# Mixture of experts: tokens sorted in three groups of 512, 1024 and 512 in place of two of 1024

### What does this kernel compute?

```python
scores = jax.nn.sigmoid(xt.astype(jnp.float32) @ gate_w.T)      # 2048 tokens, 16 experts
biased = scores + gate_b
_, idx = lax.top_k(biased, TOPK)                                # TOPK = 4
w = jnp.take_along_axis(scores, idx, axis=-1)
w = w / jnp.sum(w, axis=-1, keepdims=True)
w = w * ROUTE_SCALE
comb = jnp.zeros((T, N_EXPERTS), jnp.float32)
comb = comb.at[jnp.arange(T)[:, None], idx].add(w)

def expert_body(y, args):
    w13_e, w2_e, c_e = args
    h = _silu_and_mul(xt @ w13_e.T)
    return (y + c_e[:, None] * (h @ w2_e.T), None)
y, _ = lax.scan(expert_body, jnp.zeros_like(xt), (w13, w2, comb.T))
y = y + _silu_and_mul(xt @ w13_s.T) @ w2_s.T                    # the shared expert
```

### What does the change do?

The group sizes become a list, (4, 8, 4) tiles of tokens. Each group has slots for its own worst case: 32, 48 and 32 tiles, 112 together. The shared tiles of groups 0 and 1 (12) now stand ahead of the routed ones, those of group 2 (4) behind. Mixes of group 0 come every 10 items during group 1, those of group 1 every 3 items during group 2, those of group 2 after the last item. Statistics and norms of all groups are still computed first, then routing, group by group; TensorE starts its items when the last group has its places. The two buffers of cleared rows become three, with 14 MB in place of 12.

```diff
+MOE_GROUPS = (4, 8, 4)
...
-    GROUPS = NB
-    PER = T * TOP // P + EXPERTS
-    RT = GROUPS * PER
+    ALL = NB * TILES
+    SIZES = MOE_GROUPS
+    GROUPS = len(SIZES)
+    FIRST = [sum(SIZES[:g]) for g in range(GROUPS)]
+    PER = [n * TOP + EXPERTS for n in SIZES]
+    BEFORE = [sum(PER[:g]) for g in range(GROUPS)]
+    MOST = max(SIZES)
+    RT = sum(PER)
+    EARLY = FIRST[GROUPS - 1]
...
-    ITEMS = [("shared", i) for i in range(TILES)] + [("routed", k) for k in range(RT)] + \
-            [("shared", TILES + i) for i in range(TILES)]
+    ITEMS = [("shared", i) for i in range(EARLY)] + [("routed", k) for k in range(RT)] + \
+            [("shared", i) for i in range(EARLY, ALL)]
...
-    MIX_AT = {TILES + PER + 5 * i + 10: i for i in range(TILES)}
+    MIX_AT = {}
+    for g in range(GROUPS - 1):
+        for i in range(SIZES[g]):
+            MIX_AT[EARLY + BEFORE[g + 1] + 6 + (i + 1) * (PER[g + 1] - 8) // SIZES[g]] = FIRST[g] + i
...
             def load(k):
-                if k % PER == 0:
-                    sp.wait_ge(scattered[k // PER], 16 * TILES * TOP)
+                g, at = slots_of(k)
+                if at == 0:
+                    sp.wait_ge(scattered[g], 16 * SIZES[g] * TOP)
...
-            for i in range(GROUPS * TILES):
-                g, r = i // TILES, i % GATHERS
-                if i % TILES == 0:
+            for i in range(ALL):
+                g, r = group_of(i), i % GATHERS
+                if i == FIRST[g]:
                     for q in range(STORES):
-                        pool.wait_ge(stored[q], 16 * (g + 1) * PER // STORES)
+                        pool.wait_ge(stored[q], 16 * (BEFORE[g] + PER[g]) // STORES)
...
-            route(0)
-            count(0)
-            route(1)
-            count(1)
-            pe.wait_ge(s["xT_ready"], GROUPS * TILES // 2)
+            for g in range(GROUPS):
+                route(g)
+                count(g)
+            pe.wait_ge(s["xT_ready"], ALL // 2)
...
-            select(0)
-            lay_out(0)
-            select(1)
-            lay_out(1)
+            for g in range(GROUPS):
+                select(g)
+                lay_out(g)
...
-            for i in range(TILES, GROUPS * TILES):
+            for i in range(FIRST[GROUPS - 1], ALL):
                 mix(i)
```

More of the change, by code:

```diff
@@ L2256, in moe_stage, with group_of, slots_of @@
     ROUTE_SCALE = 2.5
-    GROUPS = NB
-    PER = T * TOP // P + EXPERTS
-    RT = GROUPS * PER
+    ALL = NB * TILES
[7 more added lines that the diff above has]
+    EARLY = FIRST[GROUPS - 1]
     LOADS, STORES, GATHERS = 4, 4, 4
-    assert INTER == P and x_rows[0].shape[0] == PER * P and PER == 48 and TILES == 8
-    ITEMS = [("shared", i) for i in range(TILES)] + [("routed", k) for k in range(RT)] + \
-            [("shared", TILES + i) for i in range(TILES)]
+    assert INTER == P and sum(SIZES) == ALL and MOST <= 8 and all(n % 2 == 0 for n in SIZES)
+    ITEMS = [("shared", i) for i in range(EARLY)] + [("routed", k) for k in range(RT)] + \
+            [("shared", i) for i in range(EARLY, ALL)]
     N = len(ITEMS)
-    MIX_AT = {TILES + PER + 5 * i + 10: i for i in range(TILES)}
+    def group_of(i):
+        return max(g for g in range(GROUPS) if FIRST[g] <= i)
+    def slots_of(k):
+        g = max(g for g in range(GROUPS) if BEFORE[g] <= k)
+        return g, k - BEFORE[g]
+    MIX_AT = {}
+    for g in range(GROUPS - 1):
+        for i in range(SIZES[g]):
+            MIX_AT[EARLY + BEFORE[g + 1] + 6 + (i + 1) * (PER[g + 1] - 8) // SIZES[g]] = FIRST[g] + i
     with ExitStack() as ctx:
@@ L2278, in moe_stage @@
         order = sb("order", [P, 2, P])
-        row = sb("row", [P, EXPERTS * EXPERTS + TILES + PER])
+        row = sb("row", [P, EXPERTS * EXPERTS + 8 + 48])
         lower = row[:, 0:EXPERTS * EXPERTS].rearrange("p (e f) -> p e f", e=EXPERTS)
-        fulls = row[:, EXPERTS * EXPERTS:EXPERTS * EXPERTS + TILES]
-        number = row[0:1, EXPERTS * EXPERTS + TILES:EXPERTS * EXPERTS + TILES + PER]
+        fulls = row[:, EXPERTS * EXPERTS:EXPERTS * EXPERTS + 8]
+        number = row[0:1, EXPERTS * EXPERTS + 8:EXPERTS * EXPERTS + 8 + 48]
@@ L2283, in moe_stage @@
         gate_w = sb("gate_w", [P, KC, EXPERTS])
         gate_b = sb("gate_b", [P, EXPERTS])
[L2285 to L2288, removed]
+        minus_half = sb("minus_half", [P, MOST])
+        h3 = sb("h3", [P, ALL, D])
+        xn = sb("xn", [P, ALL, D])
+        xT = sb("xT", [P, ALL, KC, P])
         def group(name, shape, dt=F32):
-            return [sb(f"{name}{g}", [P] + shape, dt) for g in range(GROUPS)]
@@ L2293, in moe_stage @@
[L2293 to L2307, removed]
@@ L2308, in moe_stage @@
-        below = [sb(f"below{g}", [1, PER, EXPERTS]) for g in range(GROUPS)]
-        expert_f = [sb(f"expert_f{g}", [1, PER]) for g in range(GROUPS)]
-        expert = [sb(f"expert{g}", [1, PER], mybir.dt.int32) for g in range(GROUPS)]
+            return [sb(f"{name}{g}", [P] + shape(SIZES[g]), dt) for g in range(GROUPS)]
+        stats, mv = group("stats", lambda n: [n, 6]), group("mv", lambda n: [n, 2])
+        ve, rstd = group("ve", lambda n: [n]), group("rstd", lambda n: [n])
+        scores, biased = group("scores", lambda n: [n, EXPERTS]), group("biased", lambda n: [n, SLOTS])
@@ new lines, in moe_stage @@
+        best, chosen = group("best", lambda n: [n, WIDE]), group("chosen", lambda n: [n, WIDE])
+        marked, taken = group("marked", lambda n: [n, SLOTS]), group("taken", lambda n: [n, EXPERTS])
+        weights, total = group("weights", lambda n: [n, EXPERTS]), group("total", lambda n: [n])
+        comb = group("comb", lambda n: [n, EXPERTS])
+        ahead = group("ahead", lambda n: [n + 1, EXPERTS])
+        over, tiles_of = group("over", lambda n: [EXPERTS, n]), group("tiles_of", lambda n: [EXPERTS])
@@ new lines, in moe_stage @@
+        part, base = group("part", lambda n: [EXPERTS, EXPERTS]), group("base", lambda n: [EXPERTS])
+        until = group("until", lambda n: [EXPERTS])
+        place = group("place", lambda n: [n, EXPERTS])
+        own = group("own", lambda n: [n, WIDE])
+        slot_of = group("slot_of", lambda n: [n, TOP], mybir.dt.int32)
+        same, weight = group("same", lambda n: [n, TOP, EXPERTS]), group("weight", lambda n: [n, TOP])
+        below = [sb(f"below{g}", [1, PER[g], EXPERTS]) for g in range(GROUPS)]
@@ L2312, in moe_stage @@
+        expert_f = [sb(f"expert_f{g}", [1, PER[g]]) for g in range(GROUPS)]
+        expert = [sb(f"expert{g}", [1, PER[g]], mybir.dt.int32) for g in range(GROUPS)]
         xg = [sb(f"xg{r}", [P, D]) for r in range(LOADS)]
@@ L2322, in moe_stage @@
         const_in, filled = sem("const_in"), sem("filled")
-        h3_in = [sem(f"h3_in{g}") for g in range(GROUPS)]
+        h3_in = [sem(f"h3_in{b}") for b in range(NB)]
         NAMES = ["stats_ready", "mv_ready", "ve_ready", "rstd_ready", "xn_ready", "t_full", "xT_ready", "g_full",
@@ L2342, in _ @@
         def _(sp):
-            for g in range(GROUPS):
-                sp.dma_start(h3[:, g * TILES:(g + 1) * TILES, :], h3_dram[g, :, :].rearrange("(i p) d -> p i d", p=P))\
-                    .then_inc(h3_in[g], 16)
+            for b in range(NB):
+                sp.dma_start(h3[:, b * TILES:(b + 1) * TILES, :], h3_dram[b, :, :].rearrange("(i p) d -> p i d", p=P))\
+                    .then_inc(h3_in[b], 16)
             for dst, src in ((ident[:, :], ident_dram), (gate_w[:, :, :], gate_w_dram.rearrange("(c p) n -> p c n", p=P)),
@@ L2351, in load @@
             def load(k):
-                if k % PER == 0:
-                    sp.wait_ge(scattered[k // PER], 16 * TILES * TOP)
+                g, at = slots_of(k)
+                if at == 0:
+                    sp.wait_ge(scattered[g], 16 * SIZES[g] * TOP)
                 if k >= LOADS:
                     sp.wait_ge(x_turned, k - LOADS + 1)
-                sp.dma_start(xg[k % LOADS][:, :], x_rows[k // PER][(k % PER) * P:(k % PER + 1) * P, :]).then_inc(loaded[k % LOADS], 16)
+                sp.dma_start(xg[k % LOADS][:, :], x_rows[g][at * P:(at + 1) * P, :]).then_inc(loaded[k % LOADS], 16)
             def store(k):
+                g, at = slots_of(k)
                 sp.wait_ge(y_drained, ITEMS.index(("routed", k)) + 1)
-                sp.dma_start(y_rows[k // PER][(k % PER) * P:(k % PER + 1) * P, :], ys[k % STORES][:, :]).then_inc(stored[k % STORES], 16)
+                sp.dma_start(y_rows[g][at * P:(at + 1) * P, :], ys[k % STORES][:, :]).then_inc(stored[k % STORES], 16)
             for k in range(RT + 7):
@@ L2374, in _ @@
                 sp.wait_ge(loaded[r], 16 * RT // LOADS)
-            sp.wait_ge(out_stored, 16 * GROUPS * TILES)
+            sp.wait_ge(out_stored, 16 * ALL)
         @block.gpsimd
@@ L2385, in _ @@
                 pool.wait_ge(s["slots_ready"], g + 1)
-                for i in range(TILES):
+                for i in range(SIZES[g]):
                     for j in range(TOP):
@@ L2391, in _ @@
```

(119 more changed lines are left out.)

10 lines of the change are left out of this document (5 added, 5 removed).

### Where does the old version spend its time?

The page is one execution under the profiler, slowest core; times in us unless marked ns, Lnnn a source line. Parts: engine busy times, 40 slices in busy tenths (PEclk is TensorE's granted clock), DMA queues, the critical chain, the costliest instruction groups (busy, mean ns, idle before and its releaser), DMA issues. The chain is left out here.

```text
span 4657.9 us, 94650 instructions
## 1 busy us (share of the span) xinstructions
PE 4229.8 (91%) x29548; PEld 2833.7 (61%) x29548; DVE 3195.7 (69%) x5647; ACT 2601.8 (56%) x7170; POOL 2014.6 (43%) x1670
## 2 busy tenths in 40 slices
PE   4689995999999999999999999999999968888586
PEld 2434432566666666666666666666666646566574
DVE  4555653777777777777777777777777746666645
ACT  1224442677767776767767776777677733333132
POOL 1001112555555555555555555555555513332344
PEclk8889997999999999999999999999999989898798
DMA  0000003111131112111121113111211124000165
GB/s 19 0 2 1 2 1 140 31 29 33 35 96 32 30 35 87 41 29 35 44 87 30 33 35 96 30 30 35 69 33 29 33 83 148 14 14 9 51 197 156
DMA packets 176605, 224.93 MB, mean 48 GB/s; under 512 B 39559, under 2 KB 153978, under 8 KB 174396
## 3 DMA queue, kind: packets, MB, share of 16 engines
q1 hardware_dynamic: 169596, 206.43, 15.2%
q0 software_dynamic: 6912, 17.31, 1.2%
HBM read 132.79 MB, written 54.54 MB: 40 GB/s over the span
## 5 line engine op out<-in xcount | busy, mean ns | idle before, releaser
L1657 POOL TENSOR_TENSOR lt_turn_s<-lt_raw,lt_rot_s 128x512 f32<-128x512 f32 x384 | 662.5, 1745 | 1041.9 <-DVE lt_ss L1497 1041.9
L1153 PE MATMUL lt_a<-lt_wqkv,lt_xsT 128*128 (+1 forms) x2304 | 1107.1, 604 | 2.6 <-ACT lt_xsT L1367 2.6
L1405 ACT ACTIVATE lt_sm<-lt_sm,lt_minus_max 128x128 f32<-128x128 f32 x1536 | 594.3, 396 | 1.1
L1153 PEld LDWEIGHTS lt_a<-lt_wqkv,lt_xsT 128*128 128x128 f32 x2304 | 401.7, 191 | 312.8 <-issue 297.5
L1662 POOL TENSOR_TENSOR lt_rn<-lt_ss,lt_minus_half 128x16 f32<-128x16 f32 x192 | 560.0, 2916 | 0.0
L1153 PE MATMUL lt_o<-lt_w,lt_yT 128*128 128x341 f32 x1536 | 476.7, 453 | 1.8 <-ACT lt_yT L1426 1.8
L1375 ACT ACTIVATE lt_raw<-lt_a 128x512 f32<-128x512 f32 x384 | 228.3, 595 | 437.8 <-PE lt_a L1153 435.0
L1495 DVE TENSOR_REDUCE lt_ss<-lt_turn_s 128x16 f32<-128x1024 f32 x192 | 233.3, 1215 | 290.4 <-issue 148.9
L1153 PEld LDWEIGHTS lt_o<-lt_w,lt_yT 128*128 128x128 f32 x1536 | 285.8, 191 | 161.4 <-issue 47.5
L1153 PE MATMUL lt_o<-lt_wo,lt_oT 128*128 128x256 f32 x1536 | 347.2, 379 | 0.0
L1505 DVE TENSOR_TENSOR lt_turn_c<-lt_raw,lt_rot_c 128x1024 f32<-128x1024 f32 x192 | 335.4, 1747 | 0.0
(11 more groups left out here) (289 smaller groups left out, 8559.1 us busy)
## 6 DMA issues: line engine op xcount, KB each, us to landing
lt_v_back<-lt_v SPq DMA_DIRECT2D x192, 256.0 KB, 2.9
lt_wqkv<-in_ffn_wqkv SPq DMA_DIRECT2D x6, 3072.0 KB, 11.5
lt_xs<-tower_rows SPq DMA_DIRECT2D x192, 64.0 KB, 1.8
lt_x<-tower_rows SPq DMA_DIRECT2D x96, 128.0 KB, 2.0
tower_rows<-lt_out_tile SPq DMA_DIRECT2D x96, 128.0 KB, 1.8
me_xg<-expert_rows SPq DMA_DIRECT2D x96, 128.0 KB
expert_results<-me_ys SPq DMA_DIRECT2D x96, 128.0 KB, 2.0
lt_w<-in_ffn_w SPq DMA_DIRECT2D x6, 1364.0 KB, 5.8
```

Of the source, the lines that this page charges most:

```text
L1153: return nc.tensor.matmul(out, lhsT, rhs, start=start, stop=stop)
L1405: last = nc.scalar.activation(tile, tile, ACT.Exp, bias=minus_max[b][:, r, e, i:i + 1], accum_out=total[:, r, e, i:i + 1])
L1657: last = nc.gpsimd.tensor_tensor(turn_s[:, half, :, first:first + H2], raw[b][:, half, :, other:other + H2], rot_s[:, half, first:first + ...
```

### How long did it take before?

| | |
|---|---|
| median of three | 4664.74 us (4657.66 to 4666.64) |
| profiled execution, its own time | 4659.61 us |
| its span in the profile | 4657.9 us |
| mixture of experts | from about 4358 us of the span to the end |
| PE busy, 4391 to 4437 us | 18.92 of 46 us, granted clock 0.64 |
| PE busy, 4437 to 4537 us | 99.92 of 100 us, granted clock 0.98 |
| PE busy, 4614 to 4658 us | 0.09 of 44 us |
| POOL busy, 4614 to 4658 us | 26.95 of 44 us |

### What happened to the run time?

Run time stayed within half a per cent, up by 0.16%.

The changed kernel takes 4669.13 us (median of 15 runs) beside 4661.64 us for the kernel before on the same chips (15 runs). The ratio is 1.0016, with a 95% interval of 1.0009 to 1.0023: slower by about 7.5 us, between 4 and 11 us. The forecast was 4668 us, +3.7 us.

A forecast was written before the change was run, and what follows sets the result against it. Bounds in turn: head (routing, scatter), TensorE's fixed cadence through routed tiles, GpSimd's gathers after the last. 26.0 + 3 - 20.8 - 4.5 = +3.7 us, some 4668 from 4664.7 us, range 4658 to 4679.

The forecast's parts named there:

- Tail: Gathers after the last stored result: sixteen fewer on GpSimd at 1.30 us each, a gain of 20.8 us.
- Middle: Routed tiles on TensorE: sixteen more cost 26.0 us, four more mixes, eight now every third tile, 3 us together.
- Head: Routing and scatter: earlier scatters not collected, yet the first routed tile comes earlier, a gain of 4.5 us.
- The strongest way to slower: Mixes stall at 1.3 us each, head gives nothing: +13 us, 4678 us; slower by over 0.2% had chance 0.25.

### Why was the prediction right, and where it missed?

**The cause.** The change is 7.5 us slower (4669.1 for 4661.6 us) because sixteen more tiles of slots on TensorE cost more than sixteen fewer gathers at the end give back, and the earlier start of the scatters bought almost nothing: the first routed tile comes 0.45 us earlier. From first to last routed tile the traces show 159.16 us before and 185.91 after; the gathers of the tail took 40.40 and 19.74. With the three groups kept and the tiles put back to 96, the kernel took 4644.3 us, 24.9 less. With the large group last, so that 32 gathers are in the tail again, it took 4688.7 us, 19.6 more.

**Tail: right.** Forecast was a gain of 20.8 us, sixteen gathers at 1.30 us. It was 20.66. (In two further traces of a kernel with two groups the 32 gathers took 40.8 us in place of 40.40.) GpSimd is busy 1.0 us with each and 0.3 passes until the next, and nothing else holds the end. The Trainium skill's page "DMA: Bandwidth & Descriptors", section "SWDGE vs HWDGE vs iDMA", says that a core of GpSimd computes the descriptors of such DMAs in software; the 15.16 us of busy GpSimd in a tail of 19.74 us agree with it.

**Middle: right in the tiles, a little too high in the mixes.** Forecast were 26.0 us for the tiles and 3 for four more mixes, eight of them denser; measured from the first routed tile to the first gather of the tail were 26.75 + 1.01 = 27.8. The denser mixes cost no more than the others: at every third tile they add 0.5 us each. With the large group last, and so eight mixes in place of twelve between the same 112 tiles, the middle was only 0.4 us shorter.

**Head: the step that missed.** The forecast was right that the earlier scatters are not collected, as the third group's routing, the tables and twelve shared tiles come first: TensorE's wait for scattered rows, 11.8 us, is gone, and with the large group first, scatters doubled, the kernel takes the same, 4668.6 us. But it put the first routed tile 4.5 us earlier, and it came 0.45 us earlier (83.52 us after the load of the input in place of 83.97). The term that was too small is what stands ahead of the first item: the first hidden tile was put some 2 us later, and came 7.9 us later. Of these, 1.9 us passed before TensorE's first transpose, mostly VectorE's wait of 1.49 us for the second half of the input, in which the middle group's tokens partly lie; the forecast had no such term. The routing of three groups took 3.9 us more than that of two (37.4 for 33.5 us), and their tables 2.1 us more. The twelve shared tiles gave part of it back: from the first hidden tile to the first routed one it took 19.06 us, some 2 us less than the forecast's terms give.

How much of the 3.9 us belongs to the change is open, as the granted clock in the routing differs between executions: the second group's 32 gate passes took 4.31 us in the trace of before that the forecast was made from, but 6.85 us in another trace of the same kernel, and there the routing of two groups took 36.6 us. In the changed kernel they took 6.85 us at a granted clock of 0.50, and 4.15 us when only the slots' weights were moved behind the routing. The kernel before doesn't feel this, since its scatters hold the first routed tile (83.6 to 84.4 us after the load in three traces). With three groups the routing itself is on the path: 82.7 to 83.8 us in the four traces with the tables ahead of the items. With the weights of the slots moved behind the first shared and routed tiles, the first routed tile came 9.6 us earlier in the trace, which shows that these tables bind the head; the kernel's time fell only by 1.6 us, to 4667.5, within the two intervals.

**End: not foreseen.** From the last gather to the end 11.28 us passed in place of 9.98. This is not explained. The last mix ends 5.1 us before the end in the kernel before, and 6.3 to 6.4 us in the changed kernel and three of its variants; with the large group first it is 5.1 again, and two further traces of a kernel with two groups have 5.0 and 5.1.

**The strongest way to slower** that the forecast gave (mixes at 1.3 us each and nothing from the head, +13 us) half came: the head gave almost nothing, but the mixes held. The direction, and that it stays within 0.2% (0.16% measured), came out; the size was double, 7.5 us for 3.7. In the traces the stage grew by 7.95 us: 4.05 over the forecast in the head and 1.3 at the end, less 1.2 in the middle. That the total came so near is partly luck, as the last of these made up for a part of the first.

### What carries over to other kernels?

When work is padded for the worst case by group, price each further group at its padding times the cadence of the engine that binds (here 16 tiles x 1.63 us) and set it against the serial work that it takes out of the tail (16 gathers x 1.30 us); a smaller last group can only win if it brings less padding than that. A smaller first group is worth only the wait up to the next thing that holds the first heavy tile, here the setup that runs for all groups first (routing, tables) and the filler tiles; shorten that setup before the groups. Let groups not straddle the loads of their input, or count the wait. Times of short, sparse matmuls taken from one trace don't carry over even to another execution of the same kernel, since the granted clock may be at its other level: take a second trace before a difference there is put down to a change.

### What did the runs show that was not expected?

- The granted clock in the routing was not the same in two executions of one kernel: in the unchanged kernel before, the second group's 32 gate passes took 4.31 us in one trace (clock 0.82) and 6.85 us in another (0.50). The first hidden tile moved by 3.4 us with it, the length of the stage by 0.15 us.
- The stage of the experts repeats within 0.8 us in three traces of kernels with two groups (299.40, 299.55, 300.15 us), while its start moves between 4352.0 and 4367.45 us. A change of some 7 us in the last stage is read from that stage far better than from the whole, if both stages are counted from the same load.
- A mix of four VectorE instructions (2.0 us) between tiles of 1.63 us costs TensorE only about 0.5 us, at every third tile as at every tenth.
